# Two broadcast products per step of an S4D kernel build, moved from VectorE to GpSimd

**Profiler page.** The page is one execution under the profiler, slowest core; times in us unless marked ns, Lnnn a source line. Parts: engine busy times, 40 slices in busy tenths (PEclk is TensorE's granted clock), DMA queues, the critical chain, the costliest instruction groups (busy, mean ns, idle before and its releaser), DMA issues. The chain is left out here.

```text
span 1651.9 us, 28876 instructions
## 1 busy us (share of the span) xinstructions
PE 1476.0 (89%) x9700; PEld 1316.9 (80%) x9700; DVE 1121.1 (68%) x4158; ACT 735.5 (45%) x2624; POOL 436.4 (26%) x298
## 2 busy tenths in 40 slices
PE   0457299999999999999999789999999999999999
PEld 0456198887888888888887468899998989999897
DVE  7998378888898989898878664444443544444453
ACT  3465158686868778787878431111101011011100
POOL 0233124453544544444445301010010101011010
PEclk9878599999999999999998699999999999999999
DMA  6145366465454646564646231121212111121210
GB/s 210 51 102 111 81 113 116 73 113 88 78 113 72 121 70 124 83 119 70 126 83 138 95 118 54 61 76 38 76 38 76 51 63 67 48 76 38 77 43 33
DMA packets 110521, 139.81 MB, mean 85 GB/s; under 512 B 13156, under 2 KB 96484, under 8 KB 110040
## 3 DMA queue, kind: packets, MB, share of 16 engines
q1 hardware_dynamic: 110408, 138.41, 37.3%
HBM read 62.82 MB, written 40.30 MB: 62 GB/s over the span
## 5 line engine op out<-in xcount | busy, mean ns | idle before, releaser
L720 ACT ACTIVATE P<-P,nmax 128x128 f32<-128x128 f32 (+1 forms) x1024 | 434.6, 426 | 86.2 <-DVE nmax L808 82.4
L782 POOL TENSOR_TENSOR P<-P,rden 128x512 f32<-128x512 f32 (+1 forms) x256 | 330.3, 1312 | 404.3 <-DVE rden L814 404.0
L808 DVE CUSTOM_DVE_ANT_0 P<-sc,mask 128x128 f32<-128x128 f32 (+1 forms) x1024 | 292.2, 323 | 72.3 <-PE sc L615 67.4
L645 PE MATMUL pr<-xT_hi,wq_hi 128*128 128x410 f32 x576 | 242.6, 421 | 0.8 <-DVE xT_lo L824 0.8
L1146 POOL TENSOR_TENSOR h<-h,base_b 128x1024 f32<-128x1024 f32 (+1 forms) x26 | 63.0, 2424 | 640.9 <-DVE xn L1173 640.9
L820 DVE COPY PTR<-pt 128x282 f32<-128x282 f32 x512 | 221.0, 432 | 14.7 <-PE pt L625 13.6
L1057 PE MATMUL b<-w_hi,x2T_hi 128*128 128x390 f32 (+3 forms) x624 | 214.7, 344 | 1.0 <-DVE x2T_lo L1183 1.0
L1057 PE MATMUL b<-w_lo,x2T_hi 128*128 128x390 f32 (+3 forms) x624 | 212.9, 341 | 0.0
L1057 PE MATMUL b<-w_hi,x2T_lo 128*128 128x390 f32 (+3 forms) x624 | 212.6, 341 | 0.0
L645 PE MATMUL pr<-xT_lo,wq_hi 128*128 128x410 f32 x576 | 201.3, 349 | 0.0
L645 PE MATMUL pr<-xT_hi,wq_lo 128*128 128x410 f32 x576 | 200.4, 348 | 0.0
(11 more groups left out here) (174 smaller groups left out, 2913.9 us busy)
## 6 DMA issues: line engine op xcount, KB each, us to landing
Qs<-q_hi SPq DMA_DIRECT2D x128, 205.0 KB, 4.8
Qs<-q_lo SPq DMA_DIRECT2D x64, 205.0 KB, 5.7
att_dram<-att SPq DMA_DIRECT2D x64, 205.0 KB, 2.9
at<-att_dram SPq DMA_DIRECT2D x25, 512.0 KB, 4.8
h<-h_dram SPq DMA_DIRECT2D x25, 512.0 KB, 3.3
out<-h SPq DMA_DIRECT2D x25, 512.0 KB, 2.6
h_dram<-Y SPq DMA_DIRECT2D x64, 128.0 KB, 3.0
ht<-h_dram SPq DMA_DIRECT2D x16, 512.0 KB, 6.1
```

The lines of the kernel that those rows point to most:

```text
L645: last = nc.tensor.matmul(out, w[a][:, i, cols], xT[x][:, i, :], start=(i == 0 and m == 0), stop=(i == KC - 1 and m == 2))
L720: last = nc.scalar.activation(P[rows, j % 2, i, cols], P[rows, j % 2, i, cols], ACT.Exp, scale=-1.0, bias=nmax[at], accum_out=den[at])
L782: lastp = nc.gpsimd.tensor_tensor(w, w, r, ALU.mult)
L808: lastv = v.tensor_tensor_reduce(P[0:n, j % 2, i, cols], sc[i % 2][0:n, cols], mask[0:n, m], 1.0, 3.0e38, ALU.add, ALU.min, nmax[0:n, j % ...
```

**Timings so far.**

| | before |
|---|---|
| time, median of 3 (lowest to highest) | 1652.73 us (1650.73 to 1653.71) |
| the profiled execution's own time | 1653.71 us |
| its span | 1651.9 us |
| PE busy | 1476.0 us (89%) |
| PEld busy | 1316.9 us (80%) |
| DVE busy | 1121.1 us (68%) |
| ACT busy | 735.5 us (45%) |
| POOL busy | 436.4 us (26%) |

**Reference program.**

```python
dt = exp(log_dt); Cc = C[..., 0] + 1j * C[..., 1]      # C is x: (16, 128, 64, 2)
A = -exp(inv_A_real) + 1j * A_imag                     # (128, 64)
dtA = A * dt[:, None]
Cc = Bc[None] * Cc * (exp(dtA) - 1.0) / A
V = exp(dtA[:, :, None] * ell)                         # ell = 0 .. 1023
K = 2.0 * einsum('chn,hnl->chl', Cc, V).real           # (16, 128, 1024)
h = concatenate([K, txt], axis=1)
h = h + attention(layernorm(h)) @ Wo                   # q, k, v by Wqkv
h = h + experts(layernorm(h))
```

**Modification.** GpSimd makes `turn_b` for every step and the product X2 for every step; VectorE keeps the rest. A new semaphore, `turns_ready`, tells VectorE that `turn_b` is there; GpSimd makes the next one once VectorE has read the last (`frac_ready`). GpSimd subtracts weight piece k in step k + 1, behind its two products, and the last two pieces behind the last step.

```diff
--- before.py
+++ after.py
@@ -155,7 +155,7 @@
     chain, mag_ready = sem("mix_dve_chain"), sem("mag_ready")
     re_ready, tanh_ready, base_turns = sem("re_ready"), sem("tanh_ready"), sem("base_turns")
     ph_ready, sin_ready, tab_ready = sem("ph_ready"), sem("sin_ready"), sem("tab_ready")
-    frac_ready, wave_ready = sem("frac_ready"), sem("wave_ready")
+    turns_ready, frac_ready, wave_ready = sem("turns_ready"), sem("frac_ready"), sem("wave_ready")
     q_ready, x2_ready, x_ready = sem("q_ready"), sem("x2_ready"), sem("x_ready")
     mix_done, y_copied = sem("mix_done"), sem("y_copied")
     y_stored = sem("y_stored")
@@ -257,12 +257,33 @@
 
         @block.gpsimd
         def _(pool):
+            def turns(step):
+                hs = slice(step * HCH, (step + 1) * HCH)
+                if step >= 1:
+                    pool.wait_ge(frac_ready, step)
+                nc.gpsimd.tensor_tensor(turn_b[:], TURNS[:, hs].unsqueeze(2).to_broadcast((128, HCH, 128)),
+                                        bvals[:].unsqueeze(1).to_broadcast((128, HCH, 128)), ALU.mult).then_inc(turns_ready, 1)
+
             def lo_piece(k):
                 pool.wait_ge(w_hi, k + 1)
                 nc.gpsimd.tensor_tensor(piece(W["wq_lo"], k), stage[:, k % 2, :], piece(W["wq_hi"], k).bitcast(F32), ALU.subtract).then_inc(w_lo, 1)
 
-            for k in range(PIECES):
-                lo_piece(k)
+            pool.wait_ge(loaded, 16 * LOADS)
+            pool.wait_ge(base_turns, 1)
+            turns(0)
+            for step in range(MIX_STEPS):
+                hs = slice(step * HCH, (step + 1) * HCH)
+                if step + 1 < MIX_STEPS:
+                    turns(step + 1)
+                pool.wait_ge(tab_ready, 1 if step < MIX_STEPS // 2 else 2)
+                if step >= 2:
+                    pool.wait_ge(mix_done, (step - 1) * BANKS_STEP)
+                nc.gpsimd.tensor_tensor(X2[:, step % 2], xim[:, hs].unsqueeze(2).to_broadcast((128, HCH, AH, SEQS)),
+                                        G2[:, hs].unsqueeze(3).to_broadcast((128, HCH, AH, SEQS)), ALU.mult).then_inc(x2_ready, 1)
+                if step >= 1:
+                    lo_piece(step - 1)
+            lo_piece(PIECES - 2)
+            lo_piece(PIECES - 1)
             pool.wait_ge(w_lo, PIECES)
 
         @block.vector
@@ -292,11 +313,7 @@
 
             def fraction(step, link):
 
-                hs = slice(step * HCH, (step + 1) * HCH)
-                if step >= 1:
-                    dve.wait_ge(frac_ready, step)
-                link(v.tensor_tensor(turn_b[:], TURNS[:, hs].unsqueeze(2).to_broadcast((128, HCH, 128)),
-                                     bvals[:].unsqueeze(1).to_broadcast((128, HCH, 128)), ALU.mult))
+                dve.wait_ge(turns_ready, step + 1)
                 if step >= QRING:
                     dve.wait_ge(mix_done, (step - QRING + 1) * BANKS_STEP)
                 q = Q[:, step % QRING]
@@ -370,8 +387,6 @@
                     one.wait()
                 v.tensor_tensor(X[:, step % 2], xre[:, hs].unsqueeze(2).to_broadcast((128, HCH, AH, SEQS)),
                                 G1[:, hs].unsqueeze(3).to_broadcast((128, HCH, AH, SEQS)), ALU.mult).then_inc(x_ready, 1)
-                v.tensor_tensor(X2[:, step % 2], xim[:, hs].unsqueeze(2).to_broadcast((128, HCH, AH, SEQS)),
-                                G2[:, hs].unsqueeze(3).to_broadcast((128, HCH, AH, SEQS)), ALU.mult).then_inc(x2_ready, 1)
                 dve.wait_ge(wave_ready, step + 1)
                 dve.wait_ge(mag_ready, step + 1)
                 v.tensor_tensor(Q[:, step % QRING], Q[:, step % QRING], mag_b[:], ALU.mult).then_inc(q_ready, 1)
```

**Forecast.** It took VectorE's gapless chain in the first 160 us as the bound, with GpSimd taking turns: 1652.7 us plus 38 for 16 slower passes, less 2.2 for a moved subtraction, gave 1688.7, set to 1688 us, range 1677 to 1702.

**After the run.** The edit cost 1.3% of the run time.

| | before | after |
|---|---|---|
| time, median | 1652.78 us | 1674.21 us (1671.83 to 1674.62) |
| ratio | | 1.0132, 95% interval 1.0118 to 1.0144 |
| span of the profiled execution | 1651.9 us | 1672.1 us |

What follows compares the result with a forecast made beforehand.

Steps and rivals of the forecast that it cites:

- Taking turns: First 160 us: VectorE and GpSimd run one instruction at a time, nothing overlapped; a step goes from 15.08 to 19.9 us.
- The price of a moved pass: Mixer steps: GpSimd needs about 4.6 us per 2048-element pass; 16 passes cost 2.4 us more each, +38 us.
- A subtraction that moves behind the last step gives back 2.2 us: End of the eight steps: one GpSimd subtraction moves to where stores set the end, giving back 2.2 us.
- The rest: Attention and MLP parts, behind the changed steps: they don't change.
- The rival: Mixer steps: broadcast products don't exclude each other, step falls to GpSimd's 11.5 us, kernel near 1625 us; chance of faster 0.05.

**Why the prediction was right in its direction and too high in its size.**

The change moves two broadcast products of 128x2048 a step, `turn_b` and X2, from VectorE to GpSimd. It made the kernel 21.4 us slower (1652.8 to 1674.2 us, ratio 1.0132, 1.0118 to 1.0144), where 1688 us, from 1677 to 1702, had been forecast.

**Main cause.** VectorE and GpSimd don't work at the same time where VectorE's instruction reads two operands, or is the add or the cast, and GpSimd reads SBUF as well; they take turns by the instruction. A product that left VectorE, where it took 2.2 us, came back into its chain as 3.5 us of standing, time in which an instruction has been issued and is held up by the other engine. The step grew from 15.08 to 17.49 us, two times 1.2 (`turn_b` had held VectorE for 2.3 us, with the handing on to the add). This was shown by adding work, not only by the trace: one product on GpSimd per step that nobody waits for, put into the kernel before where GpSimd had been idle, cost 22.3 us (1675.15 us), while two fills per step that read nothing, 3.6 us of work for GpSimd against the product's 3.5, cost nothing (1653.07 us against 1653.44).

**Taking turns: right.** The prediction read it from durations of the kernel before: a subtraction on GpSimd of 4.4 us beside VectorE and 2.4 alone, an add on VectorE of 3.30 instead of 1.29 us, a product of 4.48 instead of 2.28. It foretold that VectorE's and GpSimd's passes would add up, and in the trace after they do: 8.4 us of the one and 9.3 us of the other come to 17.7, and the step takes 17.49 us.

The Trainium skill states this rule on its page "SBUF — State Buffer", section "Who interferes with whom": a VectorE instruction with two SBUF inputs contends with a GpSimd instruction that reads SBUF, and not with one that only writes. By that rule the added products would cost time and the added fills none; the runs agree, with +22.3 us and -0.4 us.

**The price of a moved pass: wrong, and this is the main step that failed.** The prediction took GpSimd's rate from its subtraction, 2.2 to 2.4 us for 1024 elements, and doubled it to 4.6 us for 2048. That subtraction reads two operands in full. The moved products read broadcast ones, and took 3.46 and 3.52 us. So each of 16 passes lost 1.3 us at most and not 2.4: 16 x 1.1 = 17.6 us of the forecast loss was not there. Swapping only the operands of the added product, from broadcast to full, raised its duration from 3.53 to 4.38 us and the kernel from 1675.15 to 1682.95 us. So of the 1.1 us too much in each pass the pattern of the operands makes 0.85; the other 0.2 come from doubling the subtraction's time, since even the product with full operands took 4.38 us and not 4.6. The kernel before had a row that shows the cheaper rate, attention's product with a broadcast divisor:

```profile
L782 POOL TENSOR_TENSOR P<-P,rden 77x820 f32<-77x820 f32 x128 | 202.1, 1579 | 0.0
L782 POOL TENSOR_TENSOR P<-P,rden 128x512 f32<-128x512 f32 x128 | 133.7, 1044 | 404.3 <-DVE rden L814 404.0
```

(1579 - 1044) / (820 - 512) = 1.74 ns an element; 1044 + 1536 x 1.74 = 3.7 us for 2048, an estimate near the 3.5 that was measured, although only one operand is broadcast there.

The Trainium skill, page "GPSIMD Engine Reference", section "Elementwise — side-by-side cycle accounting", gives about 2.6 cycles an element for `tensor_tensor` and a clock of 1.2 GHz; 2048 elements make 4.4 us, an estimate, as the product with full operands measured (4.38 us). The broadcast products lie below it at 3.5 us, and there the measurement decides.

**A subtraction that moves behind the last step gives back 2.2 us: wrong, none moved.** In the kernel before, too, the seventh subtraction ran in the last step (issued at 149.02 us, after the change at 170.19) and the last two behind VectorE's last product (159.48 and 180.66). Nor would one that left the last step have given anything back: between its last two magnitude products VectorE took 10.45 us in both kernels, at whose end it waited for ScalarE's sine, 0.97 us before and 5.37 after.

What moved is a product. VectorE had made X2 of the last step while ScalarE was still at its exponentials and sine, so there it cost nothing. GpSimd makes it one step earlier (161.27 to 165.16 us), where its 3.5 us are paid in full, and none of VectorE's time is saved for it: 2.2 us of loss that the prediction's sum lacks. With both corrections the sum is 16 x 1.3 + 2.2 = 23.0 us of loss, or with the 1.2 us a pass by which the step really grew 16 x 1.2 + 2.2 = 21.4 us. Measured were 21.4 us, and the product before the last ended 21.2 us later. That it agrees to the tenth is luck, since the times of one kernel spread over some 3 us.

**The rest: right.** Attention and MLP did not change: their first statistics began 20.6 us later and the end came 20.2 us later. The rival, a step of 11.5 us with GpSimd as the only limit, did not come near: it took 17.49 us.

**The handover through semaphores is not the cause.** With X2 alone on GpSimd, which needs no round trip, the kernel took 1666.4 us (+13.5), with `turn_b` alone, which has one buffer and goes back and forth, 1662.2 us (+9.4). Taking turns gives 8 x 3.5 - 7 x 2.2 = 12.6 us for the one, whose last product had been free, and 8 x 3.5 - 8 x 2.3 = 9.6 us for the other.

**What to carry to other kernels.**

An idle GpSimd is no spare engine for a VectorE that is full of passes over two SBUF operands: before moving one, look in the trace for an instruction of either engine that takes longer beside the other, and if there is one, add the two engines' times instead of taking the larger. Price the moved pass by a row with the same operand pattern, since here full operands cost 2.1 ns an element and broadcast ones 1.7. After such a move look at ends, not at durations or at the list of waits: the standing counts as busy time. And ask of each pass that is moved where it stood: one that was free, because another engine set the pace there, costs its whole time once it lands in the full stretch.

**What the runs showed of the hardware beyond that.**

GpSimd's product depends on how its operands are read: 3.5 us for 128x2048 with both broadcast, 4.4 us with both in full, while VectorE takes 2.28 us for its broadcast products and for the full product with the magnitudes alike. A fill of 128x2048 on GpSimd (1.81 us) runs beside VectorE's passes over two operands, but stood still 0.9 us for an add of one tensor with constants.
